# Edge stage of a graph network: the attribute product's low half carries the bias, and the first product stays in its PSUM banks

## The chip, the cores and the metric

One of the cores of a Trainium2 chip runs the whole program as one launch. The metric is device time in microseconds (us). TensorE appears as PE (matmuls) and PEld (its weight loads), VectorE as DVE, ScalarE as ACT, GpSimd as POOL, SyncE as SP.

## The reference

A graph layer, a mixture of experts, four attention blocks over the nodes, and a second mixture of experts. The change lies in the edge part of the graph layer, for 20,000 edges between 1,250 nodes of 512 features, with 64 attributes for each edge:

```python
def mish(x):
    return x * jnp.tanh(jax.nn.softplus(x))
src, dst = (edge_index[0], edge_index[1])
edge_feat = jnp.concatenate([x[src], x[dst], edge_attr], axis=-1)
h = mish(edge_feat @ W1 + b1)
messages = mish(h @ W2 + b2)
agg = jax.ops.segment_sum(messages, dst, num_segments=x.shape[0])
```

`b1` and `b2` are vectors of 512.

## The kernel before

An earlier stage has already multiplied every node's row by the source and the destination part of `W1` and written the products to HBM (`ends_rows`). The edge stage, `edge_messages`, works on 40 groups of 500 edges. Each engine runs its own list of steps: four written out, a loop of two steps per turn, and five at the end. Buffers that carry a group are doubled (index `u`). In step g:

- POOL copies the indices of group g and issues eight indirect DMAs, four of `at_src` and four of `at_dst` (L443, 125 rows of 512 floats each). Their buffer is free once PE has finished the first product of group g-2. Then it splits the attributes, which lie twice in `attr` (rows 0 to 63 and again 64 to 127), into a high part in fp32r (`attr_high`, L448, 128 rows) and the rest (`attr_low`, L450, 64 rows). POOL runs ahead of the others by up to two groups.
- DVE adds `at_dst` to `at_src` (`add_ends`, L537) for group g+1.
- PE makes the first product of group g (below called A(g)) in four PSUM banks, `p_A`, one for each 128 of the 512 features: four transposes of `at_src` (L512), then the attributes' high part against `w_attr`, 128 rows (L515; weight rows 0 to 63 hold the high part of the weights, 64 to 127 their rest), then the low part against the first 64 rows (L517). All six accumulate.
- DVE evacuates each bank to `hid` with `b1` added (L552, four instructions of 128x500). Before PE writes bank f for group g, it waits until bank f of group g-1 is evacuated, and for nothing later.
- ACT and DVE compute mish: a sigmoid of `hid` (L468), an arctangent (L471), a cosine as a shifted sine (L477), and DVE multiplies `hid` by it (L568). ACT does the same for the messages of group g-2 in between (L464, L474, L480).
- PE makes the second product of group g-1 (B(g-1), L500): four tiles of 125 edges over three banks `p_B`; it waits for the multiply of L568 first. DVE adds `b2` to each tile (`take_b`, L562).
- PE sums the messages of group g-3 by destination (L494): DVE makes a 0/1 matrix `hot_dst` (L542), PE multiplies with it in the bank `p_sums`, and DVE adds to `agg` (L545). This is a visit: one for each tile of 125 nodes that the group's edges reach, so one or two for nearly every group. It stands between tile 0 and tile 1 of B.

DVE's order in a step is fixed by the code: the four evacuations, `add_ends`, the visits of g-3, `take_b(0)`, `take_b(1)`, the multiply of L568, `take_b(2)`, the messages' multiply (L572), `take_b(3)`. ACT's is: attribute loads, sigmoid of the messages, sigmoid and arctangent of `hid`, arctangent of the messages, the two cosines. SP loads the weights at the start and writes zeros for a later stage, one piece per step (L418).

At the stage's start `w_in` counts 16 for each weight load. ACT rounds `w_attr` (L484), DVE fills its rows 64 to 127 (L580), and then adds the ends of group 0. Evacuation, wait and bias are these lines:

```python
after(pe, s_preA, KC * (g - 1) + f + 1)
dve.tensor_scalar(hid[:, u, f, :], pA[:, f, 0:GE], b1_col[:, f:f + 1], None, ALU.add).then_inc(s_preA, 1)
act.wait_ge(s_preA, KC * g + KC)
```

Of the kernel before, what the change touches and what calls it, by code (L numbers as in the profile page):

```python
# [321 lines left out]
def edge_messages(nc, core, a, keep):  # L322
# [5 lines left out]
    with ExitStack() as ctx:  # L328
# [3 lines left out]
        w_attr = sb("w_attr", [2 * EDGE_DIM, D], F32R)  # L332
        w2 = sb("w2", [128, KC, D])
        b1_col, b2_rows, half_pi = sb("b1_col", [128, KC]), sb("b2_rows", [P, D]), sb("half_pi", [128, 1])
# [3 lines left out]
        attr_high, attr_low = sb("attr_high", [2 * EDGE_DIM, 2, GE], F32R), sb("attr_low", [EDGE_DIM, 2, GE], F32R)  # L338
# [3 lines left out]
        w_attr_raw = sb("w_attr_raw", [2 * EDGE_DIM, D])  # L342
# [9 lines left out]
        s_A, s_preA, s_sigA, s_atanA, s_cosA, s_hid = (sem(n) for n in ("A", "preA", "sigmoidA", "arctanA", "cosA", "hidden"))  # L352
        s_B, s_preB, s_sigB, s_atanB, s_cosB, s_msg = (sem(n) for n in ("B", "preB", "sigmoidB", "arctanB", "cosB", "message"))
        s_w_attr, s_split = sem("w_attr"), sem("attr_split")
# [43 lines left out]
        @block.sync  # L398
        def _(sp):
            sp.sem_inc(s_hot, BEFORE)  # L400
            sp.sem_inc(s_sum, BEFORE)
            sp.sem_inc(s_added, BEFORE)
            for h in range(2):
                sp.dma_start(w_attr_raw[h * EDGE_DIM:(h + 1) * EDGE_DIM, :], a["L0_gnn_W1"][2 * D:2 * D + EDGE_DIM, :]).then_inc(w_in, 16)
            attributes(sp, 0, 0)
            sp.dma_start(w2[:, :, :], a["L0_gnn_W2"].rearrange("(k p) n -> p k n", p=128)).then_inc(w_in, 16)
            sp.dma_start(b1_col[:, :], a["b1_cols"]).then_inc(w_in, 16)
            sp.dma_start(b2_rows[:, :], a["L0_gnn_b2"].rearrange("(a n) -> a n", a=1).broadcast_to([P, D])).then_inc(w_in, 16)

            def step(g, u, half):  # L410
                if in_a(g):
                    after(sp, s_A, KC * g)
                    fill(g)

            def fill(g):

                for rows, first, n in ((keep.slots_dram, 0, ROW_FILL), (keep.results_dram, FIRST_FILL, RESULT_FILL)):
                    sp.dma_start(rows[bass.ds(g * n + first, n), :], no_rows[0:n, :]).then_inc(s_filled, 16)  # L418

            sp.wait_ge(s_none, 1)  # L420
            steps(sp, step)
            sp.wait_ge(s_filled, 16 * 2 * NG)

        @block.gpsimd
        def _(pool):
            pool.memset(no_rows[:, :], 0.0).then_inc(s_none, 1)
            pool.memset(half_pi[:, :], HALF_PI).then_inc(s_pi, 1)
            rows = keep.ends_dram.rearrange("n a d -> (n a) d")

            def step(g, u, half):  # L430
# [19 lines left out]
                pool.tensor_tensor(attr_low[:, u, :], attr[0:EDGE_DIM, u, :], attr_high[0:EDGE_DIM, u, :].bitcast(F32),  # L450
# [5 lines left out]
        def _(act):  # L456
            def step(g, u, half):
# [7 lines left out]
                if in_a(g):  # L465
                    act.wait_ge(s_preA, KC * g + KC)
                    after(act, s_hid, g)
                    act.activation(th1[:, :, :], hid[:, u, :, :], ACT.Sigmoid, scale=-1.0).then_inc(s_sigA, 1)  # L468
# [14 lines left out]
            act.wait_ge(w_in, 80)  # L483
            act.activation(w_attr[:, :], w_attr_raw[:, :], ACT.Copy).then_inc(s_w_attr, 1)  # L484
            act.wait_ge(s_w_attr, 2)
# [3 lines left out]
        def _(pe):  # L489
# [14 lines left out]
            def step(g, u, half):  # L504
                if in_a(g):
                    pe.wait_ge(s_split, 2 * g + 2)
                    pe.wait_ge(s_ends, g + 1)
                    for f in range(KC):
                        after(pe, s_preA, KC * (g - 1) + f + 1)
                        for j in range(GT):  # L510

                            pe.matmul(pA[:, f, j * P:(j + 1) * P], at_src[:, u, j, f * 128:(f + 1) * 128],  # L512
                                      keep.ident[0:P, 0:P], start=(j == 0), stop=False,
                                      is_transpose=True, skip_group_check=True)
                        pe.matmul(pA[:, f, 0:GE], w_attr[:, f * 128:(f + 1) * 128], attr_high[:, u, :],  # L515
                                  start=False, stop=False, skip_group_check=True)
                        pe.matmul(pA[:, f, 0:GE], w_attr[0:EDGE_DIM, f * 128:(f + 1) * 128], attr_low[:, u, :],  # L517
                                  start=False, stop=True, skip_group_check=True).then_inc(s_A, 1)
# [10 lines left out]
            pe.wait_ge(w_in, 80)  # L529
            pe.wait_ge(s_w_attr, 2)  # L530
# [3 lines left out]
        def _(dve):  # L534
# [12 lines left out]
            def step(g, u, half):  # L547
                if in_a(g):
                    after(dve, s_B, GT * (g - 1))
                    for f in range(KC):  # L550
                        dve.wait_ge(s_A, KC * g + f + 1)
                        dve.tensor_scalar(hid[:, u, f, :], pA[:, f, 0:GE], b1_col[:, f:f + 1], None, ALU.add).then_inc(s_preA, 1)  # L552
# [13 lines left out]
                if in_a(g):  # L566
                    dve.wait_ge(s_cosA, g + 1)
                    dve.tensor_tensor(hid[:, u, :, :], hid[:, u, :, :], th1[:, :, :], ALU.mult).then_inc(s_hid, 1)  # L568
# [8 lines left out]
            dve.wait_ge(w_in, 80)  # L577
            dve.wait_ge(s_w_attr, 1)
            low = slice(EDGE_DIM, 2 * EDGE_DIM)
            dve.tensor_tensor(w_attr[low, :], w_attr_raw[low, :], w_attr[low, :].bitcast(F32), ALU.subtract).then_inc(s_w_attr, 1)  # L580
# [1592 lines left out]
```

## Time and profile before

| | |
|---|---|
| median of 3 runs | 4121.86 us (4121.48 to 4127.29) |
| the profiled execution | 4122.02 us, of which the span from first to last instruction is 4120.4 us |
| edge stage, about 186 to 1190 us | PE busy 940.8 us of 1006 us (window 184 to 1190) |
| busy in that window | DVE 557.0, ACT 561.2, POOL 665.8 us |
| mean granted TensorE clock there | 0.97 of 2.4 GHz |

The busy time of PE is modelled from the starts of its matmuls, so a wait of a tenth of a microsecond between two matmuls is read from their starts, not from the busy share. A row of the timeline merges a run of equal instructions and gives the start of the first.

### The profile page before, as it was taken

The page shows a single profiled execution, that of the slowest core. Times are in us where ns is not written, and L with a number is a line of the kernel's source. Part 1 is how long each engine was busy: PE and PEld are TensorE (multiplying, and loading weights), DVE is VectorE, ACT ScalarE, POOL GpSimd, SP SyncE. Part 2 cuts the span into 40 slices and gives each one's busy share as a digit, 9 for nine tenths or more (in the row PEclk, how much of TensorE's full clock was granted, in tenths as well). Part 3 has the DMA queues.
Part 4 walks back from the last instruction along what each step waited for, and adds up shares of the span by engine and source line. Part 5 has one row for each costly group of instructions (what it writes and reads, how often), then busy time and mean ns, then how long its engine had stood idle before and what let it go on. Part 6 is the DMA issues. An engine that isn't in the chain of part 4 may idle for free. (4 is left out here: it accounts for less than half of the span.)

```text
span 4120.4 us, 51550 instructions
## 1 busy us (share of the span) xinstructions
PE 3371.7 (82%) x15980; PEld 2252.9 (55%) x15981; DVE 1991.7 (48%) x3774; ACT 1218.6 (30%) x1541; POOL 1113.7 (27%) x956
## 2 busy tenths in 40 slices
PE   5689999999989565730799989999889988999754
PEld 2244444444458333420578767787568866787422
DVE  2146555555557252555346534555346634455412
ACT  1156656655520131213123211332113311232210
POOL 0177777776400213441100011001100011000122
PEclk9889999999998776865899989999999999999867
DMA  2244443443200103433100100001000010000034
GB/s 80 68 127 122 113 113 104 114 111 102 79 0 0 53 21 109 131 98 123 34 25 25 58 29 0 36 26 49 26 19 25 19 48 26 28 28 32 21 102 155
DMA packets 164313, 255.06 MB, mean 62 GB/s; under 512 B 71656, under 2 KB 85258, under 8 KB 164205
## 3 DMA queue, kind: packets, MB, share of 16 engines
q0 software_dynamic: 90880, 106.08, 9.6%
q1 hardware_dynamic: 55307, 124.78, 9.0%
q10 hardware_dynamic: 18018, 22.83, 2.1%
q8 instruction: 60, 0.98, 0.1%
q14 instruction: 48, 0.39, 0.0%
HBM read 204.33 MB, written 48.87 MB: 61 GB/s over the span
## 5 line engine op out<-in xcount | busy, mean ns | idle before, releaser
L500 PE MATMUL p_B<-w,hid 128*125 128x512 f32 x1280 | 568.6, 597 | 5.4 <-DVE pre L562 5.4
L1721 ACT ACTIVATE b_area<-b_area,b_neg 125x1250 f32<-125x1250 f32 x160 | 214.1, 1338 | 661.5 <-DVE b_neg L2015 661.5
L500 PEld LDWEIGHTS p_B<-w,hid 128*125 128x125 f32 x1280 | 237.6, 188 | 307.4 <-issue 302.1
L1876 PE MATMUL b_bank<-self_in,b_probT 125*125 125x128 f32 x3200 | 376.2, 273 | 2.4 <-DVE b_area L2048 2.4
L1876 PEld LDWEIGHTS b_bank<-self_in,b_probT 125*125 125x125 f32 x3200 | 364.9, 188 | 20.5 <-issue 20.5
L443 POOL DMA_INDIRECT at_src<-ends_rows,idx_src x160 | 311.8, 1949 | 193.7 <-PE p_A L517 152.9
L2012 DVE CUSTOM_DVE_ANT_0 b_area<-b_bank,b_area 125x1250 f32<-125x1250 f32 x160 | 233.6, 1460 | 237.9 <-PE b_bank L1845 210.3
L1845 PE MATMUL b_bank<-b_KT,b_q_parts 128*125 128x512 f32 (+1 forms) x1440 | 321.0, 368 | 30.7 <-DVE b_top L2012 26.4
L1659 POOL TENSOR_TENSOR b_q_parts<-agg,b_q_parts 128x500 fp32r<-128x500 f32 x40 | 46.3, 1158 | 902.7 <-ACT b_q_parts L1716 902.7
L1800 PE MATMUL b_bank<-b_zT,b_area 128*128 128x250 f32 x1280 | 280.0, 379 | 4.9 <-ACT b_zT L1680 4.9
L1845 PEld LDWEIGHTS b_bank<-b_KT,b_q_parts 128*125 128x125 f32 x1440 | 236.1, 191 | 74.3 <-DVE b_top L2012 28.4
L1646 POOL TENSOR_TENSOR b_rstd<-b_var,minus_half 125x1 f32<-125x1 f32 x80 | 54.8, 685 | 785.4 <-DVE b_var L90 785.4
L1800 PEld LDWEIGHTS b_bank<-b_zT,b_area 128*128 128x128 f32 x1280 | 246.7, 193 | 36.7 <-issue 5.8
L443 POOL DMA_INDIRECT at_dst<-ends_rows,idx_dst x160 | 252.6, 1579 | 48.8 <-issue 48.2
L2029 DVE COPY b_probT<-b_bank 125x500 f32<-125x500 f32 x320 | 202.4, 674 | 1.8
L1861 PE MATMUL b_bank<-ident,b_area 125*125 125x125 f32 x1600 | 202.1, 274 | 0.0
L494 PE MATMUL p_sums<-pre,hot_dst 125*125 125x512 f32 x392 | 183.2, 610 | 23.0 <-DVE hot_dst L542 23.0
L1861 PEld LDWEIGHTS b_bank<-ident,b_area 125*125 125x125 f32 x1600 | 188.3, 190 | 7.7
L1786 PE MATMUL b_bank<-b_cond_w,b_cond_cur 81*125 81x512 f32 x160 | 61.6, 515 | 158.4 <-DVE b_cond_w L1962 118.6
L562 DVE TENSOR_TENSOR pre<-p_B,b_rows 125x512 f32<-125x512 f32 x160 | 110.3, 690 | 128.6 <-PE p_B L500 128.6
L552 DVE TENSOR_SCALAR hid<-p_A,b_col 128x500 f32<-128x500 f32 x160 | 117.9, 738 | 75.5 <-PE p_A L517 75.5
L1890 PE MATMUL b_bank<-b_wo,b_hT 128*125 128x512 f32 x320 | 144.3, 594 | 2.7 <-ACT b_hT L1744 2.7
(319 smaller groups left out, 5402.5 us busy)
## 6 DMA issues: line engine op xcount, KB each, us to landing
b_area<-log_counts SPq DMA_DIRECT2D x40, 610.4 KB
f_w<-in_L_ffn_w ACTq DMA_DIRECT2D x24, 512.0 KB
f_rows<-expert_rows SPq DMA_DIRECT2D x27, 392.0 KB
expert_results<-f_result SPq DMA_DIRECT2D x27, 392.0 KB
attr<-in_attr_T ACTq DMA_DIRECT2D x78, 125.0 KB, 5.6
expert_rows<-no_rows SPq DMA_DIRECT2D x40, 206.0 KB
b_m_w<-in_L_gnn_m_w SPq DMA_DIRECT2D x8, 1024.0 KB
log_counts<-log_pairs SPq DMA_DIRECT2D x10, 610.4 KB
```

Source lines behind the costliest of these rows:

```text
L443: pool.indirect_dma_start(to[:, u, j, :], None, rows, bass.IndirectOffsetOnAxis(ap=idx[:, u, j:j + 1], axis=0)).then_inc(s_rows[u], 16)
L494: mm = pe.matmul(sums[:, :], hot[:, j, :], pre2[:, u, j, :], start=(j == 0), stop=(j == GT - 1))
L500: mm = pe.matmul(pB[:, j % BANKS, :], hid[:, 1 - u, k, j * P:(j + 1) * P], w2[:, k, :], start=(k == 0), stop=(k == KC - 1))
L552: dve.tensor_scalar(hid[:, u, f, :], pA[:, f, 0:GE], b1_col[:, f:f + 1], None, ALU.add).then_inc(s_preA, 1)
L1721: act.activation(prob[:, h % 2, :], prob[:, h % 2, :], ACT.Exp, bias=neg[:, h % 2, :], accum_out=den[:, h % 2, :]).then_inc(s_P, 1)
L1800: mm = pe.matmul(pair_half[:, half, h * W2P:(h + 1) * W2P], weight[:, k, head * 128:(head + 1) * 128], zT[:, k, :], start=(k == 0), stop=( ...
L1845: mm = pe.matmul(score[:, at0:at0 + n], q_parts[:, u, mine, h, :], KT[:, other, h, at0:at0 + n], start=(mine + other == 0), stop=(mine == 1))
L1861: mm = pe.transpose(turned[:, b, t * P:(t + 1) * P], prob[:, h % 2, (t0 + t) * P:(t0 + t + 1) * P], keep.ident[0:P, 0:P])
L1876: mm = pe.matmul(att_sum[:, h * DH:(h + 1) * DH], probT[:, h % 2, t, :], V[:, t * D + h * DH:t * D + (h + 1) * DH], start=(t == 0), stop=( ...
L1890: mm = pe.matmul(rest[0:P, :], attT[:, k, :], w["wo"][:, k, :], start=(k == 0), stop=(k == KC - 1))
L2012: dve.tensor_tensor_reduce(prob[:, h % 2, :], score[:, 0:NODES], log_cur[:, u, :], 1.0, -3.0e38, ALU.add, ALU.max, top[:, h % 2, :]).then_ ...
L2029: dve.tensor_copy(probT[:, o, 4 * b:4 * b + 4, :].rearrange("p t m -> p (t m)"), turned[:, b, 0:4 * P]).then_inc(s_e[b], 1)
```

## The change

The low part of the attributes gets 64 more rows. Two of them, 64 and 96, are constant ones; the others are zero. The weights of this product are a new tile, `w_bias`: rows 0 to 63 are the attribute weights in fp32r, row 64 is `b1` rounded to fp32r, row 96 the rest of `b1`, and all else zero. So L517's product runs over 128 rows instead of 64 and adds the bias. `w_attr` and the high product stay.

The four evacuations are gone. ACT's sigmoid reads the four banks (128x2000), and DVE's multiply reads them again and writes `hid`. PE may then write `p_A` for group g only after the multiply of group g-1: one wait on `s_hid` ahead of A(g) in place of four on `s_preA`.

To fill the constant rows POOL does nine more instructions at the start of the stage, ahead of the first gather. SP loads `w_bias_raw` with three DMAs (128 KB, and twice 2 KB) and no longer `b1_col`; ACT and DVE each do one more instruction on the weights.

```diff
-        attr_high, attr_low = sb("attr_high", [2 * EDGE_DIM, 2, GE], F32R), sb("attr_low", [EDGE_DIM, 2, GE], F32R)
+        attr_high, attr_low = (sb(n, [2 * EDGE_DIM, 2, GE], F32R) for n in ("attr_high", "attr_low"))
+        BIAS_HIGH, BIAS_LOW = slice(64, 65), slice(96, 97)
...
             attributes(sp, 0, 0)
+            sp.wait_ge(s_raw, 1)
+            sp.dma_start(w_bias_raw[0:EDGE_DIM, :], a["L0_gnn_W1"][2 * D:2 * D + EDGE_DIM, :]).then_inc(w_in, 16)
+            for row in (BIAS_HIGH, BIAS_LOW):
+                sp.dma_start(w_bias_raw[row, :], a["L0_gnn_b1"].rearrange("(a n) -> a n", a=1)).then_inc(w_in, 16)
             sp.dma_start(w2[:, :, :], a["L0_gnn_W2"].rearrange("(k p) n -> p k n", p=128)).then_inc(w_in, 16)
-            sp.dma_start(b1_col[:, :], a["b1_cols"]).then_inc(w_in, 16)
...
             pool.memset(half_pi[:, :], HALF_PI).then_inc(s_pi, 1)
+            pool.memset(w_bias_raw[:, :], 0.0).then_inc(s_raw, 1)
+            pool.memset(rest[:, :], 0.0).then_inc(s_rest, 1)
+            pool.wait_ge(s_rest, 1)
+            for u in range(2):
+                pool.tensor_copy(attr_low[EDGE_DIM:2 * EDGE_DIM, u, :], rest[:, :]).then_inc(s_rest, 1)
+            pool.wait_ge(s_rest, 3)
+            pool.memset(rest[:, :], 1.0).then_inc(s_rest, 1)
+            pool.wait_ge(s_rest, 4)
+            for u in range(2):
+                for row in (BIAS_HIGH, BIAS_LOW):
+                    pool.tensor_copy(attr_low[row, u, :], rest[row.start - EDGE_DIM:row.stop - EDGE_DIM, :]).then_inc(s_rest, 1)
+            pool.wait_ge(s_rest, 8)
...
                 if in_a(g):
-                    act.wait_ge(s_preA, KC * g + KC)
+                    act.wait_ge(s_A, KC * g + KC)
                     after(act, s_hid, g)
-                    act.activation(th1[:, :, :], hid[:, u, :, :], ACT.Sigmoid, scale=-1.0).then_inc(s_sigA, 1)
+                    act.activation(th1[:, :, :], pA[:, :, 0:GE], ACT.Sigmoid, scale=-1.0).then_inc(s_sigA, 1)
...
-            act.wait_ge(w_in, 80)
+            act.wait_ge(w_in, 112)
             act.activation(w_attr[:, :], w_attr_raw[:, :], ACT.Copy).then_inc(s_w_attr, 1)
-            act.wait_ge(s_w_attr, 2)
+            act.activation(w_bias[:, :], w_bias_raw[:, :], ACT.Copy).then_inc(s_w_attr, 1)
...
                     pe.wait_ge(s_ends, g + 1)
+                    after(pe, s_hid, g)
                     for f in range(KC):
-                        after(pe, s_preA, KC * (g - 1) + f + 1)
...
-                        pe.matmul(pA[:, f, 0:GE], w_attr[0:EDGE_DIM, f * 128:(f + 1) * 128], attr_low[:, u, :],
+                        pe.matmul(pA[:, f, 0:GE], w_bias[:, f * 128:(f + 1) * 128], attr_low[:, u, :],
                                   start=False, stop=True, skip_group_check=True).then_inc(s_A, 1)
...
             def step(g, u, half):
-                if in_a(g):
-                    after(dve, s_B, GT * (g - 1))
-                    for f in range(KC):
-                        dve.wait_ge(s_A, KC * g + f + 1)
-                        dve.tensor_scalar(hid[:, u, f, :], pA[:, f, 0:GE], b1_col[:, f:f + 1], None, ALU.add).then_inc(s_preA, 1)
                 if more(g):
                     add_ends(g + 1, 1 - u, half + u)
...
                     dve.wait_ge(s_cosA, g + 1)
-                    dve.tensor_tensor(hid[:, u, :, :], hid[:, u, :, :], th1[:, :, :], ALU.mult).then_inc(s_hid, 1)
+                    after(dve, s_B, GT * (g - 1))
+                    dve.tensor_tensor(hid[:, u, :, :], pA[:, :, 0:GE], th1[:, :, :], ALU.mult).then_inc(s_hid, 1)
...
-            low = slice(EDGE_DIM, 2 * EDGE_DIM)
-            dve.tensor_tensor(w_attr[low, :], w_attr_raw[low, :], w_attr[low, :].bitcast(F32), ALU.subtract).then_inc(s_w_attr, 1)
+            for w, raw, low in ((w_attr, w_attr_raw, slice(EDGE_DIM, 2 * EDGE_DIM)), (w_bias, w_bias_raw, BIAS_LOW)):
+                dve.tensor_tensor(w[low, :], raw[low, :], w[low, :].bitcast(F32), ALU.subtract).then_inc(s_w_attr, 1)
```

Two places in the engines' order of instructions show what moves. POOL at the start of the edge stage, before (`no_rows` and `half_pi` are constants for other stages and for ACT, the copies are group 0's indices):

```order
L426 MEMSET no_rows 125x512
L427 MEMSET half_pi 128x1
L435 COPY idx_src<-src_i 125x4
L436 COPY idx_dst<-dst_i 125x4
L443 DMA at_src<-ends_rows,idx_src 125x512
```

and of the change (`attr_rest` is the tile `rest`):

```order
L431 MEMSET no_rows 125x512
L432 MEMSET half_pi 128x1
L433 MEMSET w_bias_raw 128x512
L434 MEMSET attr_rest 64x500
L437 CAST attr_low<-attr_rest 64x500 x2
L439 MEMSET attr_rest 64x500
L443 CAST attr_low<-attr_rest 1x500 x4
L452 COPY idx_src<-src_i 125x4
L453 COPY idx_dst<-dst_i 125x4
L460 DMA at_src<-ends_rows,idx_src 125x512
```

Three memsets and six casts now stand between the constants and the first gather.

DVE in the loop, from the start of a step to the destination matrix, before:

```order
L552 TENSOR_SCALAR hid<-p_A,b_col 128x500
L551 REGISTER_ALU
L552 TENSOR_SCALAR hid<-p_A,b_col 128x500
L536 ISA
L537 TENSOR_TENSOR at_src<-at_src,at_dst 125x2048
L371 ISA
L371 TENSOR_LOAD visits
L371 ISA x2
L375 REGISTER_ALU
L375 UNCONDITIONAL_BRANCH
L375 ISA
L542 TENSOR_TENSOR hot_dst<-node_id,dst_f 125x500
```

and of the change:

```order
L365 ISA
L555 TENSOR_TENSOR at_src<-at_src,at_dst 125x2048
L373 ISA
L373 TENSOR_LOAD visits
L373 ISA x2
L377 REGISTER_ALU
L377 UNCONDITIONAL_BRANCH
L377 ISA
L560 TENSOR_TENSOR hot_dst<-node_id,dst_f 125x500
```

The addition of the ends and the destination matrix are now the first two operations of DVE's step; four evacuations stood ahead of them.

## Rows read from the trace of the kernel before

**Rows 1.** windows, the edge stage's middle; us, then busy time and count of PE, PEld, DVE, ACT, POOL, PEclk, DMA share, GB/s
```profile
256.00:1150.00 894.00, 879.60 (x2497) 407.77 (x2496) 520.23 (x509) 530.40 (x306) 612.91 (x436) 1.00 0.39 106
```

**Rows 2.** PE in order of time, one step: start us, busy us, engine, line, operation [idle before]
```profile
500.00 0.59 PE L512 MATMUL p_A<-ident,at_src 125*128 125x125 f32 x4
...
504.86 3.70 PE L500 MATMUL p_B<-w,hid 128*125 128x512 f32 x8
508.56 3.70 PE L494 MATMUL p_sums<-pre,hot_dst 125*125 125x512 f32 x8
...
522.39 0.59 PE L512 MATMUL p_A<-ident,at_src 125*128 125x125 f32 x4
```

**Rows 3.** DVE in order of time, the same step
```profile
504.97 0.74 DVE L552 TENSOR_SCALAR hid<-p_A,b_col 128x500 f32<-128x500 f32 x1 [0.49 <-PE p_A L517]
...
507.83 0.67 DVE L542 TENSOR_TENSOR hot_dst<-node_id,dst_f 125x500 f32 x1
...
516.40 2.23 DVE L568 TENSOR_TENSOR hid<-hid,th 128x2000 f32<-128x2000 f32 x1
```

**Rows 4.** PE in order of time, the step at 1123 us
```profile
1128.42 3.70 PE L500 MATMUL p_B<-w,hid 128*125 128x512 f32 x8
1131.96 3.60 PE L494 MATMUL p_sums<-pre,hot_dst 125*125 125x512 f32 x8
```

**Rows 5.** ACT in order of time, the step at 500 us
```profile
512.63 1.96 ACT L477 ACTIVATE th<-th,half_pi 128x2000 f32<-128x2000 f32 x1
```

**Rows 6.** groups by line and shape, 100 to 1000 us; count, then busy us, mean ns, idle before
```profile
L562 DVE TENSOR_TENSOR pre<-p_B,b_rows 125x512 f32<-125x512 f32 x132 | 91.0, 690 | 103.9 <-PE p_B L500 103.9
...
L568 DVE TENSOR_TENSOR hid<-hid,th 128x2000 f32<-128x2000 f32 x34 | 76.2, 2240 | 6.8 <-ACT th L477 6.8
...
L517 PE MATMUL p_A<-attr_low,w_attr 64*128 64x500 f32 x139 | 70.6, 508 | 0.0
L515 PE MATMUL p_A<-attr_high,w_attr 128*128 128x500 f32 x139 | 68.0, 489 | 0.0
```

**Rows 7.** POOL in order of time, start of the stage
```profile
186.50 0.53 POOL L426 MEMSET no_rows<- 125x512 f32 x1 [59.44 <-POOLq L79]
...
188.50 1.41 POOL L443 DMA_INDIRECT at_src<-ends_rows,idx_src  x1 [1.18 <-issue]
...
200.52 0.62 POOL L448 CAST attr_high<-attr 128x500 fp32r<-128x500 f32 x1
```

**Rows 8.** DVE in order of time, start of the stage
```profile
212.26 2.29 DVE L537 TENSOR_TENSOR at_src<-at_src,at_dst 125x2048 f32<-125x2048 f32 x1 [7.02 <-DMA at_dst<-ends_rows,idx_dst]
```

**Rows 9.** windows, columns as in rows 1: in the start, and in a step
```profile
194.00:197.00 3.00, 0.00 (x0) 0.00 (x0) 0.00 (x0) 0.00 (x0) 2.39 (x3) 0.50 1.05 249
...
526.00:528.00 2.00, 2.00 (x9) 1.24 (x9) 1.38 (x2) 0.66 (x1) 0.00 (x0) 1.00 0.01 4
```

**Rows 10.** POOL in order of time, the step at 500 us
```profile
505.87 3.15 POOL L443 DMA_INDIRECT at_src<-ends_rows,idx_src  x1 [2.91 <-PE p_A L517]
509.31 1.21 POOL L443 DMA_INDIRECT at_dst<-ends_rows,idx_dst  x1 [0.30 <-issue]
...
520.02 3.18 POOL L443 DMA_INDIRECT at_dst<-ends_rows,idx_dst  x1 [0.31 <-issue]
```

**Rows 11.** PE in order of time, groups 0 to 2
```profile
214.70 1.07 PE L512 MATMUL p_A<-ident,at_src 125*128 125x125 f32 x4 [39.36 <-DVE at_src L537]
...
222.60 0.78 PE L517 MATMUL p_A<-attr_low,w_attr 64*128 64x500 f32 x1
...
255.86 0.59 PE L512 MATMUL p_A<-ident,at_src 125*128 125x125 f32 x4
```

**Rows 12.** DVE in order of time, group 0's multiply
```profile
231.27 2.24 DVE L568 TENSOR_TENSOR hid<-hid,th 128x2000 f32<-128x2000 f32 x1 [4.92 <-ACT th L477]
```

**Rows 13.** all engines in order of time, the step of group 3
```profile
281.46 2.29 DVE L537 TENSOR_TENSOR at_src<-at_src,at_dst 125x2048 f32<-125x2048 f32 x1 [1.20 <-DMA at_dst<-ends_rows,idx_dst]
...
284.67 3.70 PE L494 MATMUL p_sums<-pre,hot_dst 125*125 125x512 f32 x8 [1.56 <-DVE hot_dst L542]
```

More of the change, by code:

```diff
@@ L330, in edge_messages @@
         sem = lambda n: core.sem("p2_" + n)
-        w_attr = sb("w_attr", [2 * EDGE_DIM, D], F32R)
+        w_attr, w_bias = (sb(n, [2 * EDGE_DIM, D], F32R) for n in ("w_attr", "w_bias"))
         w2 = sb("w2", [128, KC, D])
-        b1_col, b2_rows, half_pi = sb("b1_col", [128, KC]), sb("b2_rows", [P, D]), sb("half_pi", [128, 1])
+        b2_rows, half_pi = sb("b2_rows", [P, D]), sb("half_pi", [128, 1])
         idx_src, idx_dst = (sb(n, [P, 2, GT], I32) for n in ("idx_src", "idx_dst"))
@@ L341, in edge_messages @@
         hot = sb("hot_dst", [P, GT, P])
-        w_attr_raw = sb("w_attr_raw", [2 * EDGE_DIM, D])
+        w_attr_raw, w_bias_raw = (sb(n, [2 * EDGE_DIM, D]) for n in ("w_attr_raw", "w_bias_raw"))
+        rest = sb("attr_rest", [EDGE_DIM, GE])
         pA = core.ps("p2_A", [128, KC, 512], F32, ctx)
@@ L350, in edge_messages @@
         s_zero, s_hot, s_sum, s_added = sem("zero"), sem("hot"), sem("sum"), sem("added")
-        s_A, s_preA, s_sigA, s_atanA, s_cosA, s_hid = (sem(n) for n in ("A", "preA", "sigmoidA", "arctanA", "cosA", "hidden"))
+        s_A, s_sigA, s_atanA, s_cosA, s_hid = (sem(n) for n in ("A", "sigmoidA", "arctanA", "cosA", "hidden"))
         s_B, s_preB, s_sigB, s_atanB, s_cosB, s_msg = (sem(n) for n in ("B", "preB", "sigmoidB", "arctanB", "cosB", "message"))
-        s_w_attr, s_split = sem("w_attr"), sem("attr_split")
+        s_w_attr, s_split, s_rest, s_raw = sem("w_attr"), sem("attr_split"), sem("rest"), sem("bias_raw")
         ROWS = 16 * 2 * GT
@@ L449, in step @@
                 pool.wait_ge(s_split, 2 * g + 1)
-                pool.tensor_tensor(attr_low[:, u, :], attr[0:EDGE_DIM, u, :], attr_high[0:EDGE_DIM, u, :].bitcast(F32),
+                pool.tensor_tensor(attr_low[0:EDGE_DIM, u, :], attr[0:EDGE_DIM, u, :], attr_high[0:EDGE_DIM, u, :].bitcast(F32),
                                    ALU.subtract).then_inc(s_split, 1)
@@ L527, in step @@
                         second(g, u, j)
-            pe.wait_ge(w_in, 80)
-            pe.wait_ge(s_w_attr, 2)
+            pe.wait_ge(w_in, 112)
+            pe.wait_ge(s_w_attr, 4)
+            pe.wait_ge(s_rest, 8)
             steps(pe, step)
@@ L576, in _ @@
             dve.wait_ge(s_zero, 1)
-            dve.wait_ge(w_in, 80)
-            dve.wait_ge(s_w_attr, 1)
-            low = slice(EDGE_DIM, 2 * EDGE_DIM)
-            dve.tensor_tensor(w_attr[low, :], w_attr_raw[low, :], w_attr[low, :].bitcast(F32), ALU.subtract).then_inc(s_w_attr, 1)
+            dve.wait_ge(w_in, 112)
+            dve.wait_ge(s_w_attr, 2)
+            for w, raw, low in ((w_attr, w_attr_raw, slice(EDGE_DIM, 2 * EDGE_DIM)), (w_bias, w_bias_raw, BIAS_LOW)):
+                dve.tensor_tensor(w[low, :], raw[low, :], w[low, :].bitcast(F32), ALU.subtract).then_inc(s_w_attr, 1)
             add_ends(0, 0, 0)
@@ L2150 @@
     data["attr_T"] = data["edge_attr_64"].T
-    data["b1_cols"] = data["L0_gnn_b1"].reshape(KC, 128).T
     data["router0"] = data["L0_ffn_router_w"].reshape(KC, 128, EXPERTS).transpose(1, 0, 2)
```

## The prediction

> **What bounds the kernel now.** I read the window of the edge stage first, then one step of it engine by engine, then the stage's start, since the change touches only this stage. In 894 us of its middle PE is busy 879.6 us at a granted clock of 1.00, while DVE has 520 us, ACT 530 and POOL 613 [rows 1]. So what comes off DVE is worth nothing by itself; what counts is where PE waits. All later stages stay as they are.
>
> One step takes 22.39 us, from the transposes of one group to those of the next [rows 2]. In it PE waits at one place. Tile 0 of the second product starts at 504.86 and the sums at 508.56, 3.70 us later, while DVE's destination matrix ends at 508.50 (507.83 + 0.67) [rows 2, 3]. In the step at 1123 us, which has no ends left to add, the same distance is 3.54 us [rows 4]. PE therefore loses 0.16 us per step to a matrix that comes late, because DVE's four evacuations and the addition of the ends stand ahead of it. The last evacuation starts at 504.97, after the bank's last product, and the rest of DVE's list follows it [rows 3].
>
> The stage begins with PE idle for 39.36 us until the first ends are added [rows 11].
>
> The measurement can tell about 0.2%, 8.2 us, from no change.
>
> **The change, part by part.**
>
> *1. Evacuations leave DVE: -5.6 us.* DVE's step then begins with the addition, as soon as the gather has landed. POOL's last gather of the step ends at 520.02 + 3.18 = 523.20, and the DMA engines are idle from 526 on (share 0.01) [rows 9, 10]. That is 3.6 us into the step of 522.39. Addition to 5.9, matrix to 6.6 us; PE wants it 8.40 us into the step (4.86 us from the first transposes to tile 0, and 3.54). It is early by 1.8 us, and the distance becomes that of rows 4. Groups 4 to 38 have the wait: 35 x 0.16 = 5.6. The second visit of a step also waits for DVE; nothing of that changes, as both visits' DVE work follows PE's sums.
>
> *2. The low product over 128 rows: nothing.* Both attribute products have 500 columns; the one over 64 rows takes 508 ns in the mean, the one over 128 rows 489 [rows 6]. The bounds from these rows are -3 us (160 x 19 ns, if the longer row count were the quicker) and +3 us; I take 0, since rows stand side by side in the array and the columns are alike.
>
> *3. The wait ahead of A(g): nothing in the loop.* It stands ahead of everything PE does in step g. The multiply ends at 518.63, and PE begins the next first product at 522.39: it has 3.76 us to spare, 3.6 after part 1 [rows 2, 3]. Its start is set by take_b(1), so by PE itself: the cosine is done at 514.59, 1.8 us ahead [rows 5], and ACT's chain now starts 0.7 us sooner, since the last evacuation's 0.74 us no longer stands between. The new reading from PSUM must not cost 3.6 us. A DVE addition of 512 columns with one input in PSUM takes 690 ns, the multiply of 2000 columns from SBUF 2240 [rows 6]: 1488 more columns for 1550 ns, one column per 1.04 ns with the same start, so both already run at one rate. I take 2.24 us for the multiply from four banks. The Trainium skill (VectorE: DVE Perf Modes, the errata section's cycle table) speaks against the change here: a PSUM source costs 62 cycles more than an SBUF source at the start of an instruction, 0.065 us by its clock, and its rules for kernel authors advise a copy to SBUF where several operations follow. The trace does not show this cost; by the page the sum would be 0.1 us higher, from the two multiplies at the start that PE waits for.
>
> *4. Nine instructions on POOL ahead of the first gather: -1.0 us, between -3 and +5.8.* From the first memset to the first gather POOL takes 2.0 us now [rows 7]. Three memsets at about 0.5 and six casts at 0.66 (0.62 in the row of 128x500, plus a little between two) give 5.5, with the three waits 5.8 us: the first gather goes from 188.5 to 194.3. Would all of it arrive at PE, the term is +5.8. But now the DMA engines are full at that time (share 1.05 in 194 to 197) [rows 9], with the weights, the attributes and the zero fills, some 2 MB ahead of or beside the gathers. The eight gathers are issued by 200.52 [rows 7] and are in use only at 212.26 [rows 8], 11.7 us later; in the loop the data is there 3 us after the last issue (523.2 to 526). In the change the other transfers have the engines to themselves until 194.3, and the gathers, issued by 200.5 + 5.8 = 206.3, meet a nearly empty queue. With the loop's lag they land at 209.3 (-3.0), with the lag of now at 218.1 (+5.8). I take 5 us of lag, 211.3, since ACT's next attribute load still falls among them. SP's three further DMAs bring 0.13 MB to that queue and hold up w2 by 2 us; nobody is near waiting for it, as PE starts at 214.7.
>
> The memset of `agg` on DVE runs beside POOL's new work. The Trainium skill (GPSIMD Engine Reference, Key points) says that POOL shares its SBUF interfaces with DVE and is in contention with DVE instructions with two SBUF inputs or in a 2-port mode. For two inputs the trace agrees: a gather takes 3.15 or 3.18 us where the addition or the messages' multiply runs and 1.21 elsewhere [rows 10]. For a memset it does not: the gather beside it took 1.41 [rows 7]. So I leave the 5.8.
>
> *5. Groups 0 to 2: +0.4 us.* PE may now begin A(1) only after group 0's multiply. A(0) ends at 223.38; the multiply ends at 233.51 [rows 11, 12], 10.1 us later, 9.4 without the evacuation. Then A(1) at the low clock, 8.7 us like A(0) (214.70 to 223.38), and the four tiles of B(0) at 3.43 (three tiles lie between 512.1 and 522.39), 13.7. The low clock (0.50 while PE idles [rows 9]) will hold a little into B(0): I add 1.1, the cost of 2.2 us of work at half the level. Sum 32.9 against 32.5 from 223.38 to 255.86 now, where PE did A(1) early and then stood before tile 3, for DVE that waited for gather 2. Bounds: -0.7 without the loss at the clock, +1.7 with twice as much and a little.
>
> *6. The step of group 3: -1.6 us.* Its sums wait 1.56 us for the matrix, since gather 4 lands late and the addition starts at 281.46 [rows 13]. Of the stretched gather issues (3.15 against 1.21) two of three go: the addition no longer coincides with the first, and the multiply has but one input in SBUF. That is up to 3.9 us sooner.
>
> Sum: -5.6 - 1.0 + 0.4 - 1.6 = -7.8 on the profiled execution's 4122.0, so 4114.2; the median of the runs is 0.2 lower, which I neglect.
>
> **The rivals.**
>
> *A. The gathers land with the loop's lag:* term 4 is -3.0, and with no loss at the clock term 5 is -0.7: 4111. For it, the empty queue; against it, gather 2 lands late too (PE stood for it), with little else in the queue.
>
> *B. The preamble arrives in full:* +5.8 for -1.0 gives 4121.0; with +1.7 in term 5, 4122.3. For it: an issue that is late is late. Against it: the full DMA engines.
>
> *C. The matrix is not what PE waits for,* since the gather lands later than I think or the visit's registers take the time: -5.6 is lost, 4119.8. Against it stand rows 4.
>
> *D. The loop closes on the multiply, and the kernel is slower.* If the multiply over four banks (or the sigmoid of 2000 columns from PSUM) were dear enough, PE would stand ahead of every A(g). The point is 3.6 us more than now. No row shows DVE with 2000 columns from PSUM. At a third of the rate the multiply takes 6.7 us, 4.5 more: 0.9 x 38 = 34 us of stand, 4148. Against it is the rate of rows 6.
>
> That the change does not do what it says can be left aside: the evacuations are gone from DVE's list and the wait is there.
>
> **How the numbers follow.** Forecast 0.47, A 0.25, B 0.14, C 0.08, D 0.06. The forecast lies at the edge of what can be told (4113.6): a quarter of its own chance and nearly all of A fall below, so faster 0.37; B, C and the rest are within, 0.57; D is slower, 0.06. The range leaves D out, and reaches from A less a microsecond for the product of part 2 to B with 2 us more for it: 4110 to 4124.5.
>
> **What would show it.** Right: steps of 22.23 us; the sums 3.54 us after tile 0; the destination matrix done by 6.6 us into a step; the multiply at 2.24 us and done 3.6 us before PE's transposes; PE's first transposes at 213 to 214 (now 214.70) in spite of a first gather at 194; PE idle for 9.4 us between A(0) and A(1). Wrong: idle time of PE before the transposes of a step (D), a first transpose at 217 or later (B), a distance still of 3.70 (C), or low products longer than 0.51 us.

## The result, and the profile after

The change took 4051.68 us in the median of four runs (4047.53 to 4059.46); the kernel before took 4124.57 beside it (4121.48 to 4127.61). The ratio is 0.9831, with a 95% interval of 0.9813 to 0.985: faster by 1.7%, 73 us, where 7.8 us were forecast. The profiled execution took 4047.53 us, its span 4045.9.

The edge stage, from its first instruction to its last, takes 937.3 us where it took 1001.4: 64.1 of the 74.5 us between the two profiled executions. Another 6.9 lie in the attention blocks (1939.2 to 1932.3), which the change doesn't touch. In the profiled executions that stage is longer wherever DVE evacuates (1939.2, 1943.0 and 1939.9 us in before, e1 and e7) and takes 1930.9 to 1932.9 in the seven without; so some 7 us go with the evacuations outside the edge stage, and why is open. Below, versions are compared by the edge stage and by its single step.

One step takes 20.71 us (502.37 to 523.08) where it took 22.39 [rows 2]. PE and its weight loads in order of time, in one step of the change; the columns are as in [rows 2], and "..." marks rows left out:

```profile
502.37 0.59 PE L529 MATMUL p_A<-ident,at_src 125*128 125x125 f32 x4
...
502.71 0.47 PE L532 MATMUL p_A<-attr_high,w_attr 128*128 128x500 f32 x1
502.80 0.19 PEld L534 LDWEIGHTS p_A<-attr_low,w_bias 128*128 128x128 f32 x1
503.02 0.39 PE L534 MATMUL p_A<-attr_low,w_bias 128*128 128x500 f32 x1
...
503.25 0.59 PE L529 MATMUL p_A<-ident,at_src 125*128 125x125 f32 x4
...
505.91 3.60 PE L517 MATMUL p_B<-w,hid 128*125 128x512 f32 x8
...
509.34 3.60 PE L511 MATMUL p_sums<-pre,hot_dst 125*125 125x512 f32 x8
...
523.08 0.59 PE L529 MATMUL p_A<-ident,at_src 125*128 125x125 f32 x4
```

The first product takes 3.54 us (502.37 to tile 0 at 505.91); it took 4.86. The sums start 3.43 us after tile 0, which is less than the 3.54 of the step that had no late matrix [rows 4]. The two rows to look at are PEld L534 at 502.80 and PE L532 at 502.71: the weights of the low product are loaded while the high product runs, and the low product follows 0.31 us after it. The kernel before, same view, one bank of the step of [rows 2]:

```profile
500.35 0.48 PE L515 MATMUL p_A<-attr_high,w_attr 128*128 128x500 f32 x1
...
500.75 0.18 PEld L517 LDWEIGHTS p_A<-attr_low,w_attr 64*128 64x128 f32 x1 [0.24 <-issue]
500.76 0.49 PE L517 MATMUL p_A<-attr_low,w_attr 64*128 64x500 f32 x1
...
501.17 0.41 PEld L512 LDWEIGHTS p_A<-ident,at_src 125*128 125x128 f32 x4 [0.23 <-issue]
501.17 0.65 PE L512 MATMUL p_A<-ident,at_src 125*128 125x125 f32 x4
```

There the weights of L517, 64 rows, are loaded only at 500.75, when that product itself starts (500.76), 0.41 us after the high product; and those of the next transposes only with them, at 501.17. Neither load lies beside the product ahead of it. "<-issue" says that the loader waited for nothing that the profile shows; such idle time alone stands at many hidden loads too, so the mark is a load that starts with its own product. There were eight of these in every step. A bank after the first takes 1.22 or 1.23 us before (transposes 0.41, high 0.40 or 0.41, low 0.41) and 0.88 or 0.89 in the change (0.35, 0.31, 0.23).

DVE in order of time, the same step of the change:

```profile
503.17 2.28 DVE L555 TENSOR_TENSOR at_src<-at_src,at_dst 125x2048 f32<-125x2048 f32 x1
505.37 0.67 DVE L560 TENSOR_TENSOR hot_dst<-node_id,dst_f 125x500 f32 x1
...
517.02 2.23 DVE L582 TENSOR_TENSOR hid<-p_A,th 128x2000 f32<-128x2000 f32 x1
```

The addition starts 0.80 us into the step, the matrix ends at 506.04 (3.7 us into it, up to 5.9 in other steps) and PE wants it at 509.34. The multiply ends at 519.25, 3.83 us ahead of PE's transposes at 523.08.

Groups by line and shape, 100 to 1000 us, columns as in [rows 6]:

```profile
L582 DVE TENSOR_TENSOR hid<-p_A,th 128x2000 f32<-128x2000 f32 x36 | 80.3, 2232 | 1.3 <-ACT th L494 1.3
...
L534 PE MATMUL p_A<-attr_low,w_bias 128*128 128x500 f32 x148 | 58.7, 396 | 0.0
```

The multiply from four banks takes 2232 ns against 2240 from SBUF. The low product's mean went from 508 ns to 396. A busy PE is modelled from the next start, so this is no duration of the product alone: it's where the time between two products is written down.

All engines in order of time, the start of the stage in the change:

```profile
186.91 0.53 POOL L431 MEMSET no_rows<- 125x512 f32 x1 [61.12 <-POOLq L79]
...
194.46 1.41 POOL L460 DMA_INDIRECT at_src<-ends_rows,idx_src  x1 [1.18 <-issue]
...
205.57 1.21 POOL L460 DMA_INDIRECT at_dst<-ends_rows,idx_dst  x1 [0.30 <-issue]
...
214.50 2.29 DVE L555 TENSOR_TENSOR at_src<-at_src,at_dst 125x2048 f32<-125x2048 f32 x1 [13.35 <-DMA at_dst<-ends_rows,idx_dst]
...
216.94 1.06 PE L529 MATMUL p_A<-ident,at_src 125*128 125x125 f32 x4 [41.18 <-DVE at_src L555]
...
230.43 2.29 DVE L555 TENSOR_TENSOR at_src<-at_src,at_dst 125x2048 f32<-125x2048 f32 x1 [13.64 <-DMA at_dst<-ends_rows,idx_dst]
...
232.64 2.23 DVE L582 TENSOR_TENSOR hid<-p_A,th 128x2000 f32<-128x2000 f32 x1
...
235.02 1.06 PE L529 MATMUL p_A<-ident,at_src 125*128 125x125 f32 x4 [12.64 <-DVE hid L582]
...
255.18 0.59 PE L529 MATMUL p_A<-ident,at_src 125*128 125x125 f32 x4
```

And the step of group 3:

```profile
278.01 2.29 DVE L555 TENSOR_TENSOR at_src<-at_src,at_dst 125x2048 f32<-125x2048 f32 x1 [4.60 <-DMA at_dst<-ends_rows,idx_dst]
...
281.42 3.70 PE L511 MATMUL p_sums<-pre,hot_dst 125*125 125x512 f32 x8 [1.82 <-DVE hot_dst L560]
```

### The profile page after: what moved, and what is told of

Its sections match the earlier page's. It is cut to its first block and busy times, and to the rows that moved or that the text cites. A ratio compares the mean times of both kernels' runs of the same rounds, so it can differ in the third digit from the quotient of the medians.

```text
span 4045.9 us, 51250 instructions
## 1 busy us (share of the span) xinstructions
PE 3293.6 (81%) x15980; PEld 2252.2 (56%) x15981; DVE 1887.3 (47%) x3615; ACT 1215.3 (30%) x1542; POOL 1004.3 (25%) x965
## 5 line engine op out<-in xcount | busy, mean ns | idle before, releaser
L517 PE MATMUL p_B<-w,hid 128*125 128x512 f32 x1280 | 562.1, 592 | 0.9 <-DVE pre L575 0.9
L517 PEld LDWEIGHTS p_B<-w,hid 128*125 128x125 f32 x1280 | 240.0, 188 | 294.6 <-issue 291.6
L460 POOL DMA_INDIRECT at_src<-ends_rows,idx_src x160 | 196.8, 1230 | 207.9 <-PE p_A L534 162.7
L460 POOL DMA_INDIRECT at_dst<-ends_rows,idx_dst x160 | 201.8, 1261 | 48.7 <-issue 48.4
L563 DVE TENSOR_TENSOR agg<-agg,p_sums 125x512 f32 x49 | 33.7, 688 | 290.3 <-PE p_sums L511 290.3
```

What stands on the lines that cost most here:

```text
L460: pool.indirect_dma_start(to[:, u, j, :], None, rows, bass.IndirectOffsetOnAxis(ap=idx[:, u, j:j + 1], axis=0)).then_inc(s_rows[u], 16)
L517: mm = pe.matmul(pB[:, j % BANKS, :], hid[:, 1 - u, k, j * P:(j + 1) * P], w2[:, k, :], start=(k == 0), stop=(k == KC - 1))
```

## The experiments

Of the 1.68 us per step, 1.32 lie in the first product, which the prediction had left alone. The first theory was that a matmul over 64 rows puts the array in another mode, that each change between it and the products over 125 or 128 rows stands alone (its weights aren't loaded beside the product ahead of it), and that the 64 more rows took eight such changes out of every step. "Change of mode" is below the name for a step from a product over 64 rows to one over 65 or more, or back; the runs show what it costs, not what the array does in it. The others: the gain comes from the evacuations that are gone (from banks that DVE no longer reads, or from waits between PE's banks), or the low product is slow by itself, whatever its neighbours are. All ran against the kernel before. The first four went together, on one chip, and the other four on another.

**e1: the evacuations back.** The change with DVE's four evacuations (they add 0, since the product brings the bias), the four waits of PE and the reads of `hid` as before; the low product keeps its 128 rows and the bias.

```diff
-                    after(pe, s_hid, g)
                     for f in range(KC):
+                        after(pe, s_preA, KC * (g - 1) + f + 1)
...
+                        dve.tensor_scalar(hid[:, u, f, :], pA[:, f, 0:GE], 0.0, None, ALU.add).then_inc(s_preA, 1)
```

> The change with the four evacuations (and their waits) back; the low product keeps its 128 rows with the bias in it. Theory R (the gain comes from the row count of the low product: a weight load for 64 rows is not overlapped with the product before it, nor the next load with the 64-row product): the first product of a group stays at about 3.44 us, the step is near 20.97 us, and the time about 4067 us. Rival P (the gain comes from the evacuations and the wait per bank on the weight load of the transposes): the first product is back at 4.86 us, the time about 4120 us.

4082.91 us (4073.86 to 4088.49) beside 4118.24: 0.9915 (0.9893 to 0.9937). So the rows alone, with nothing taken off DVE, are worth 38.4 us of edge stage (963.0). The first product is at 3.54 us as in the change, so the evacuations have no part in its gain; but a step takes 21.1 to 21.5 us (one 21.75), where 20.97 were expected, and the time is 16 us above the 4067 expected. All engines in order of time:

```profile
517.54 3.59 PE L518 MATMUL p_B<-w,hid 128*125 128x512 f32 x8
517.75 0.68 DVE L571 TENSOR_SCALAR hid<-p_A 128x500 f32<-128x500 f32 x1 [0.20 <-PE p_A L535]
...
518.34 2.28 DVE L556 TENSOR_TENSOR at_src<-at_src,at_dst 125x2048 f32<-125x2048 f32 x1
...
520.54 0.67 DVE L561 TENSOR_TENSOR hot_dst<-node_id,dst_f 125x500 f32 x1
...
521.26 3.70 PE L512 MATMUL p_sums<-pre,hot_dst 125*125 125x512 f32 x8
```

PE starts the sums at 521.26, 3.72 us after tile 0, and the matrix ends at 521.21 (520.54 + 0.67). PE is now 1.32 us earlier at this place, while DVE's list behind the last bank (evacuation, addition, matrix: 3.46 us) is as long as ever, and in about half of the 35 steps the addition starts up to 0.6 us later still. In the longest of them DVE waits for the gathered ends:

```profile
651.09 2.29 DVE L556 TENSOR_TENSOR at_src<-at_src,at_dst 125x2048 f32<-125x2048 f32 x1 [0.55 <-DMA at_dst<-ends_rows,idx_dst]
```

**e2: the low product over 64 rows again.** The change in all else. It leaves the bias out.

```diff
-    pe.matmul(pA[:, f, 0:GE], w_bias[:, f * 128:(f + 1) * 128], attr_low[:, u, :],
+    pe.matmul(pA[:, f, 0:GE], w_bias[0:EDGE_DIM, f * 128:(f + 1) * 128], attr_low[0:EDGE_DIM, u, :],
```

> The change with the low product over 64 rows again, without evacuations; the bias is left out of the computation. R: the first product is back at 4.86 us; what is left is the 0.16 us wait and the start, as in the prediction: 4112 to 4118 us. P: the first product stays at 3.44 us, about 4052 us.

4106.86 us (4104.26 to 4111.67): 0.9975 (0.9965 to 0.9986). The edge stage takes 994.0 us, 7.4 less than before: this is the part of the change that the prediction had seen. The first product is back at 4.86 us and the step at 22.12. The sums start 3.53 us after tile 0, not 3.43: a last tenth of the switch falls into tile 0.

**e3: the low product over 65 rows.** The rest of `b1` (row 96) is left out, the part in row 64 stays.

```diff
+    pe.matmul(pA[:, f, 0:GE], w_bias[0:EDGE_DIM + 1, f * 128:(f + 1) * 128], attr_low[0:EDGE_DIM + 1, u, :],
```

> The low product over 65 rows: the bias's rounded part is in, its rest is left out. If 64 rows are a mode of the array that has to be switched (R1), 65 rows behave as 128: 4052 us. If a load has to have the row count of its neighbours (R2), or the cost goes with the missing rows (R3): 4100 to 4116 us.

4050.78 us (4044.54 to 4058.68): 0.9838 (0.9817 to 0.9859), the edge stage 937.5, the step 20.72. PE and PEld in order of time:

```profile
503.43 0.47 PE L532 MATMUL p_A<-attr_high,w_attr 128*128 128x500 f32 x1
503.52 0.19 PEld L534 LDWEIGHTS p_A<-attr_low,w_bias 65*128 65x128 f32 x1
503.74 0.39 PE L534 MATMUL p_A<-attr_low,w_bias 65*128 65x500 f32 x1
...
503.97 0.48 PE L529 MATMUL p_A<-ident,at_src 125*128 125x125 f32 x3
```

The load of 65 rows lies beside the high product, just as that of 128. One row more than 64 gives the whole effect, so it is not the amount of rows. Row 64 holds constant ones here; that these aren't needed for the gain is shown by e5 below, which has none.

**e4: both attribute products over 64 rows.** If the 64-row product were slow by itself, a second one would cost as much again; if the change of mode is what costs, the two now share it, and a bank keeps two changes. It leaves out the product of the high attributes and the weights' rest, and the bias.

```diff
+    pe.matmul(pA[:, f, 0:GE], w_attr[0:EDGE_DIM, f * 128:(f + 1) * 128], attr_high[0:EDGE_DIM, u, :],
```

> As e2, and the high product also over 64 rows (the product of the high attributes with the rest of the weights is left out, and the bias). R1 (a switch costs, and there are still two per bank, around the pair of products): the first product at about 4.86 us, and the time within 6 us of e2. If every 64-row product costs by itself (R4), three loads per bank are exposed instead of two: about 5.6 us for the first product, e2 plus 25 to 30 us.

4107.08 us (4101.39 to 4110.73): 0.9969 (0.9958 to 0.998), the edge stage 992.5, the step 22.12, all as in e2. PE and PEld in order of time, one bank:

```profile
500.39 0.18 PEld L532 LDWEIGHTS p_A<-attr_high,w_attr 64*128 64x128 f32 x1 [0.16 <-issue]
500.40 0.49 PE L532 MATMUL p_A<-attr_high,w_attr 64*128 64x500 f32 x1
500.50 0.19 PEld L534 LDWEIGHTS p_A<-attr_low,w_bias 64*128 64x128 f32 x1
500.73 0.39 PE L534 MATMUL p_A<-attr_low,w_bias 64*128 64x500 f32 x1
501.04 0.41 PEld L529 LDWEIGHTS p_A<-ident,at_src 125*128 125x128 f32 x4 [0.35 <-issue]
```

Here the two places are seen apart. The high product's load has moved to the product's own start, "[0.16 <-issue]"; the low product's load, 64 rows beside a product of 64 rows, is hidden, and that product follows after 0.33 us; and the load of the transposes, again over 125 rows, stands alone. Not the count of 64-row products, but the count of changes sets the time. What a single change costs depends on its neighbours: into 64 rows it is 0.18 us here (500.40 - 499.87 = 0.53 from the transposes to the high product, 0.35 in the change), and 0.10 in before (from the high product to the low one 0.41 for 0.31); the way out of 64 rows costs more in before, 0.24 (0.41 for 0.23, and 0.06 on the transposes). The 0.18 us below is the mean of both ways.

**e5: the four low products together.** As e2, but behind all four banks' high products, so that two changes are left in a step instead of eight. It leaves the bias out.

```diff
+                    for f in range(KC):
+                        pe.matmul(pA[:, f, 0:GE], w_bias[0:EDGE_DIM, f * 128:(f + 1) * 128], attr_low[0:EDGE_DIM, u, :],
```

> As e2 (low products over 64 rows, bias left out), but the four low products of a group stand together behind the four banks' transposes and high products: two switches between 64 and more rows per group instead of eight. R1 (the switch costs, 1.41 us over eight of them, 0.18 each): the step is near 21.06 us, the edge stage near 952 us (e2 994.0, the change 937.3), the time about 4064 us. Rival R5 (each 64-row product costs about 0.35 us wherever it stands): as e2, 4107 us.

4063.15 us (4053.0 to 4068.4) beside 4119.3: 0.9858 (0.9837 to 0.9879). The edge stage takes 956.2 us, the step 21.11. PE and PEld in order of time, the end of the first product:

```profile
509.51 0.59 PE L529 MATMUL p_A<-ident,at_src 125*128 125x125 f32 x4
...
511.84 0.47 PE L532 MATMUL p_A<-attr_high,w_attr 128*128 128x500 f32 x1
512.24 0.75 PEld L535 LDWEIGHTS p_A<-attr_low,w_bias 64*128 64x128 f32 x4 [0.24 <-issue]
512.25 1.17 PE L535 MATMUL p_A<-attr_low,w_bias 64*128 64x500 f32 x4
...
513.34 0.29 PEld L517 LDWEIGHTS p_B<-w,hid 128*125 128x125 f32 x2 [0.35 <-issue]
```

Two idle places, at 512.24 and 513.34, where there were eight; the three other low products follow each other closely (four in 1.10 us). The first product takes 3.84 us and the sums follow tile 0 by 3.53: 0.40 us more than in the change for two changes of mode. Against the eight of e2 (1.32 + 0.10 = 1.42 us) that is 0.20 and 0.18 us for each. No run has this order over 128 rows, but products beside no change start at the same distances as in the change (0.35 and 0.31 us), so the order itself gives nothing that the rows show. Eight changes, two and none give steps of 22.12, 21.11 and 20.71; e2 and e5 have the same products over the same rows and the same work on DVE and ACT.

**e6: DVE fills the constant rows.** Eight of the nine instructions go from POOL's start to DVE, behind its fill of `agg`; the ninth, which clears `w_bias_raw`, stays with POOL.

```diff
-            pool.memset(rest[:, :], 0.0).then_inc(s_rest, 1)
...
+            dve.memset(rest[:, :], 0.0).then_inc(s_rest, 1)
```

> The change, with the constant rows filled by DVE while it waits for the weights, so that only one of POOL's nine new instructions is left ahead of the first gather. If the gathers' issue sets the start (S1): they land 5.3 us earlier, the first transposes come at about 211.7 instead of 216.9 us, and the time falls by 5 us against the change. If the DMA engines set it (S2, the prediction's term 4): the first transposes stay within 2 us of 214.7, and the time falls by 2 us or less.

4043.74 us (4038.37 to 4045.64): 0.9818 (0.9799 to 0.9836); the edge stage takes 933.3 us, 4.0 less than the change. All engines in order of time:

```profile
189.75 1.41 POOL L449 DMA_INDIRECT at_src<-ends_rows,idx_src  x1 [1.18 <-issue]
...
195.09 2.58 DVE L589 CAST attr_low<-attr_rest 1x500 fp32r<-1x500 f32 x4
...
213.65 2.29 DVE L544 TENSOR_TENSOR at_src<-at_src,at_dst 125x2048 f32<-125x2048 f32 x1 [5.16 <-DMA at_dst<-ends_rows,idx_dst]
...
216.09 1.07 PE L518 MATMUL p_A<-ident,at_src 125*128 125x125 f32 x4 [39.95 <-DVE at_src L544]
```

POOL's first gather is at 189.75, 4.71 us earlier than in the change, but the first ends are added only 0.85 us earlier (213.65 for 214.50; 1.2 us if both are counted from the stage's first instruction, at 187.29 and 186.91). So the issue of the first gathers does not alone set their landing. The ends of group 1 profit more: they are added at 222.48 and not at 230.43, so they no longer stand ahead of group 0's multiply, and PE is idle for 9.47 us between A(0) and A(1) instead of 12.64:

```profile
222.48 2.29 DVE L544 TENSOR_TENSOR at_src<-at_src,at_dst 125x2048 f32<-125x2048 f32 x1 [6.54 <-DMA at_dst<-ends_rows,idx_dst]
...
231.72 0.65 PE L518 MATMUL p_A<-ident,at_src 125*128 125x125 f32 x2 [9.47 <-DVE hid L571]
```

A(2) starts at 250.53 for 255.18. It is the quickest version here, but its gain on the change (1.5 us between the medians on one chip, with ranges that overlap) can't be told from none by the times; only the stage shows it.

**e7: the ends behind the visits.** e1, with DVE's addition of the ends moved from ahead of the destination matrix to behind it, so that the matrix is no longer late. If e1's loss is that wait, it goes.

```diff
-                if more(g):
-                    add_ends(g + 1, 1 - u, half + u)
                 if in_v(g, 3):
                     visits(dve, g - 3, lambda n, v: mark_and_add(g - 3, n, v))
+                if more(g):
+                    add_ends(g + 1, 1 - u, half + u)
```

> As e1 (evacuations back, low product over 128 rows), but DVE adds the ends after the visits, so that the destination matrix comes 2.3 us earlier. If the shorter first product only makes PE wait longer for that matrix (I1: in e1 the sums follow tile 0 after 3.73 to 4.07 us instead of 3.44): the distance falls to 3.44, the step from about 21.15 to 20.71 us, the edge stage from 963 to about 947, the time by about 16 us. If the rest of e1's gap to the change is something else (I2): no change against e1 (4083 us).

4055.75 us (4055.42 to 4058.48): 0.9851 (0.9834 to 0.9868); the edge stage takes 939.4 us, 23.6 less than e1 and 2.1 more than the change. All engines in order of time:

```profile
506.61 3.60 PE L518 MATMUL p_B<-w,hid 128*125 128x512 f32 x8
...
507.84 1.54 DVE L561 TENSOR_TENSOR hot_dst<-node_id,dst_f 125x500 f32 x1 [0.36 <-issue]
...
510.04 3.60 PE L512 MATMUL p_sums<-pre,hot_dst 125*125 125x512 f32 x8
...
514.39 2.28 DVE L556 TENSOR_TENSOR at_src<-at_src,at_dst 125x2048 f32<-125x2048 f32 x1
```

The matrix (507.84 + 1.54) is ready 0.66 us before the sums, which follow tile 0 by 3.43 us, and the step is 20.71: all of e1's loss in the loop was this wait. Of the 23.6 us, 6.3 are the step of group 3 (27.00 to 20.72 us) and 17.7 lie behind it; 0.4 are lost ahead of it. The gain is larger than the 16 us expected, which left out that step and the later additions. The four evacuations, still there, cost nothing in the loop. The whole program is still 10.5 us slower than the change on the same chip (next run), with 2.1 us of that in the edge stage and 9.0 in the attention blocks (1939.9 for 1930.9).

**The change once more**, on the chip of e5 to e7, so that these have it beside them.

> The change unaltered, beside these three: 4051 us, with its edge stage within 1 us of 937.3; what the median moves against that lies in the later stages.

4045.20 us (4042.17 to 4054.02): 0.9828 (0.9806 to 0.9849), the edge stage 937.3, as expected; the time is 6 us below the 4051 expected.

| version | low product, rows | changes of mode in a step | DVE evacuates | first product, us | tile 0 to sums | step | edge stage |
|---|---|---|---|---|---|---|---|
| before | 64 | 8 | yes | 4.86 | 3.70 | 22.39 | 1001.4 |
| e2 | 64 | 8 | no | 4.86 | 3.53 | 22.12 | 994.0 |
| e4 | 64, high too | 8 | no | 4.85 | 3.53 | 22.12 | 992.5 |
| e5 | 64, together | 2 | no | 3.84 | 3.53 | 21.11 | 956.2 |
| e1 | 128 | 0 | yes | 3.54 | 3.72 (to 4.36) | 21.1 (to 21.75) | 963.0 |
| e7 | 128 | 0 | yes, ends later | 3.55 | 3.43 | 20.71 | 939.4 |
| e3 | 65 | 0 | no | 3.55 | 3.43 | 20.72 | 937.5 |
| change | 128 | 0 | no | 3.54 | 3.43 | 20.71 | 937.3 |

In the edge stage the two parts of the change are worth 38.4 us (e1) and 7.4 us (e2) alone and 64.1 together. The 18.3 us between are no third effect: with the rows alone PE gets to the matrix sooner than DVE (e1), and with the evacuations gone, or behind e7's order, DVE is in time.

## Why the prediction was wrong, point by point

*1. Evacuations leave DVE (-5.6): the mechanism right, the size too small.* The matrix ends 3.7 to 5.9 us into the step, where 6.6 were allowed. From before to e2 the step got 0.27 us shorter: 0.17 from tile 0 to the sums, as counted, and 0.10 more behind them (sums to next transposes 13.83 us before, 13.74 in e2). The 0.10 goes with the wait and was not counted: that stretch is 13.84 us in e1, where the sums wait, and 13.74 in e7, which has the evacuations but no wait. Over 35 steps the two make 9.5 us and not 5.6. All of e2, start included, is 7.4 us of edge stage, and the prediction's whole sum was 7.8. That they are so near is partly luck: the loop gave 4 us more than forecast, and the start took as much back (A(2) at 259.08 us for 255.86, so +3.2 where terms 4 and 5 have -0.6).

*2. The low product over 128 rows (nothing, -3 to +3): this step failed.* It put at nothing, from the mean busy times, what is worth 1.32 us in the first product and 0.10 in tile 0; over 40 groups 57 us, and e2 and the change differ by 56.7 us of edge stage. The step compared two means of the busy time, 508 and 489 ns [rows 6], and reasoned that rows stand side by side and columns are alike. That says nothing of what lies between products. A check was at hand: the first transposes of [rows 2] are at 500.00 and tile 0 at 504.86, and the weight loads of that stretch (above) show where it goes. Two loads uncovered in each bank, taken at the 0.18 us of L517's own load, would have given an estimate of 8 x 0.18 x 40 = 58 us, had I asked what covers them. The Trainium skill has the rule that leads to this question (TensorEngine Tiling (Array Packing), Key Properties): "Changing tiling mode (not just tile) drains the TensorE". If a plain product over 64 rows between longer ones counts as such a mode, which is how e2 to e5 are read here, the trace agrees, by the loads at 500.75 and 501.17 of before that start with their own products; a drain as such stands in no row, and the price, 0.18 us, is that of the runs.

*3. The wait ahead of A(g) (nothing in the loop): right.* The multiply takes 2232 ns from the banks and is done 3.83 us ahead of PE. Rival D had no ground. The surcharge that the Trainium skill names for a PSUM source (VectorE: DVE Perf Modes, the cycle table) isn't seen: 2232 ns are 8 less than from SBUF, and ACT's sigmoid from the banks has a mean of 1827 ns, for 1.87 us from `hid` before.

*4. POOL's nine instructions (-1.0): the wrong side.* The first gather is at 194.46, as forecast (194.3). The first ends are added at 214.50 and not at 211.3, and PE starts at 216.94 for 214.70: +2.2 us, of which 0.4 are a later start of the whole stage (186.91 for 186.50 [rows 7]); inside the bounds of -3 and +5.8, between the forecast and rival B. The last of the eight issues ends at 206.78 (205.57 + 1.21), so the lag is 7.7 us where 5 were taken; it was 11.7 before. Most of the late start does not arrive at PE, but less is hidden than I gave to the full queues, and e6 shows that group 1's gathers are late too, which the term did not have.

*5. Groups 0 to 2 (+0.4): the sum right by luck, its terms not.* From the end of A(0) to A(2) it is 32.8 us (222.38 to 255.18), where it was 32.5 and 32.9 were forecast. But PE is idle for 12.64 us and not 9.4, since DVE adds the ends of group 1 at 230.43 and only then multiplies, at 232.64: what stands ahead of the multiply in DVE's list was not counted. Against that, A(1) takes 6.4 us for 8.7 forecast. A(0), which the term left alone, takes 5.4 us for 8.7: banks of 1.70 us for 2.16 while the granted clock is 0.50, and the last two at a clock that has come up (0.85 in the window 220 to 222, 1.00 after it; 0.50 there in before and in e2). So A(2) starts at 255.18, 0.68 us earlier than before, where e2 has it at 259.08.

*6. The step of group 3 (-1.6): there in e2, not in the change.* In e2 the step is 22.55 us for 23.96. In the change the addition starts at 278.01 for 281.46, 3.45 us sooner, but PE has come earlier too and still waits 1.82 us (1.56 before): 22.79 us. Without the wait it is 20.72 in e7. So most of what PE gains in this step goes into waiting for the same late gather.

That two of three stretched gather issues go was too little: of the 320 issues of the stage 97 take over 2 us in before and 6 in the change, and in a step of the loop none is left. Beside the addition one still takes 3.32 us (at 214.56); beside the multiply that reads the banks one takes 1.21 (at 517.62). In e1 and e7, whose multiply reads both inputs from SBUF as before, 91 and 94 are over 2 us. So the last gather is issued by 518.83, and the addition starts 0.80 us into the step of 502.37 (up to 3.0 in others) and not 3.6.

All the rivals lie 59 us and more above the result. None had PE itself as the place of the gain, though the first view read says that PE is busy for 879.6 of 894 us: with PE the bound, what had to be asked first was what in its busy time isn't work.

## What to carry to other kernels

Between matmuls read the starts and the weight loads, not the mean busy time: a load that starts with its own product, "<-issue", in every bank is a cost, and here it was eight times 0.18 us, in the mean, in each step. Rows that hold nothing but zeros can pay: over 65 rows and over 128 (nothing between was run) the short product costs no change beside products of 125 and 128 rows; or put the short ones next to each other. And when PE gets faster at one place, find again what comes late next to it; 18.3 of the 56.7 us were lost to a matrix that had been late by only 0.16 us before.

## What the hardware showed that was not expected

- A plain matmul over 64 rows between matmuls over 125 and 128 rows costs 0.18 to 0.20 us at each change, in the mean of both ways, at a granted clock of 1.00; over 65 rows it costs nothing (e2, e3, e5). Two 64-row products next to each other start 0.33 us apart (e4), as two over 128 rows do (0.31).
- A weight load over 128 rows is hidden behind a product that uses all 128 rows (502.80 beside 502.71 in the change), so a load doesn't need rows of its own to be covered.
- PE's granted clock came up within or right behind the first product of group 0 in every version with two changes of mode or none (0.85 in 220 to 222 us in the change, 0.80 in 222 to 224 in e1, 0.77 there in e5), and stayed at 0.50 through it in the three with eight (before, e2, e4); why, no run here tells apart.
- In before 98 of the 320 gather issues on POOL start while DVE runs the addition or a multiply with both inputs in SBUF, and 97 of these take 2.3 to 3.2 us, no other more than 2. In the change 61 issues lie beside the multiply with one input in PSUM, and 60 of them stay under 2 us (the one that doesn't also meets the addition).
- A multiply of 128x2000 with one source in four PSUM banks takes 2232 ns, with both in SBUF 2240.
